# A causal mask made by TensorE ahead of the exponential, in the place of zeroing by GpSimd behind it

**Trace summary.** The page is one execution under the profiler, slowest core; times in us unless marked ns, Lnnn a source line. Parts: engine busy times, 40 slices in busy tenths (PEclk is TensorE's granted clock), DMA queues, the critical chain, the costliest instruction groups (busy, mean ns, idle before and its releaser), DMA issues. The chain is left out here.

```text
span 6077.6 us, 155124 instructions
## 1 busy us (share of the span) xinstructions
PE 5275.7 (87%) x45964; PEld 2025.5 (33%) x45964; DVE 4965.0 (82%) x9349; ACT 4071.7 (67%) x8263; POOL 1244.8 (20%) x2868
## 2 busy tenths in 40 slices
PE   7978888888888887888868999999999999999787
PEld 4642222222222222555532222222222222222366
DVE  5547777777777775899989999999999999999366
ACT  3427677777776776222227999999989999999511
POOL 0003333333333333566540000000000000000022
PEclk9988788988888888888878999999999999999989
DMA  5541111111111111544430011111111101110266
GB/s 160 187 141 44 55 55 55 55 55 55 55 55 55 52 54 42 152 133 134 133 93 25 28 31 34 34 34 34 34 34 34 33 29 33 33 34 29 84 195 188
DMA packets 378442, 424.91 MB, mean 70 GB/s; under 512 B 114992, under 2 KB 276304, under 8 KB 377584
## 3 DMA queue, kind: packets, MB, share of 16 engines
q1 hardware_dynamic: 377584, 414.38, 23.0%
HBM read 233.73 MB, written 178.26 MB: 68 GB/s over the span
## 5 line engine op out<-in xcount | busy, mean ns | idle before, releaser
L1201 DVE TENSOR_REDUCE b_bank_max<-b_scores 128x2 f32<-128x1024 f32 x2048 | 2340.6, 1213 | 141.8 <-PE b_scores L1044 101.8
L1151 ACT ACTIVATE b_probs<-b_scores_t 128x512 f32<-128x512 f32 x4096 | 2226.5, 596 | 258.1 <-PE b_scores_t L1057 215.8
L1151 ACT ACTIVATE a_probs<-a_scores_t 128x512 f32<-128x512 f32 (+3 forms) x3072 | 1342.3, 490 | 607.7 <-PE a_scores_t L1057 578.1
L1079 PE MATMUL b_out_acc<-b_probs,b_v_ones 128*32 128x256 f32 x16384 | 1335.8, 397 | 53.6 <-ACT b_out_tile L1134 50.5
L1195 DVE CUSTOM_DVE_ANT_0 a_added<-a_scores,hide 128x128 bf16<-128x128 f32 (+3 forms) x2048 | 903.2, 486 | 281.6 <-PE a_scores L1044 247.7
L1079 PE MATMUL a_out_acc<-a_probs,a_v_ones 128*32 128x256 f32 (+1 forms) x10240 | 872.6, 417 | 28.9 <-ACT a_probs L1151 26.6
L1044 PE MATMUL b_scores<-b_k_ops,b_q_ops 48*128 48x512 f16 x4096 | 806.6, 391 | 75.9 <-DVE b_bank_max L1201 59.5
L1057 PE MATMUL b_scores_t<-b_q_ops,b_k_ops 50*128 50x512 f16 x4096 | 812.3, 393 | 61.2 <-issue 47.3
L1201 DVE TENSOR_REDUCE a_bank_max<-a_scores 128x2 f32<-128x1024 f32 x512 | 626.0, 1223 | 174.1 <-PE a_scores L1044 168.5
L993 POOL TENSOR_SCALAR_AFFINE_SELECT a_probs<-a_probs 128x128 f32<-128x128 f32 x2048 | 583.9, 294 | 865.5 <-ACT a_probs L1151 832.4
L1044 PE MATMUL a_scores<-a_k_ops,a_q_ops 48*128 48x512 f16 (+3 forms) x3072 | 546.8, 371 | 174.9 <-DVE a_bank_max L1195 87.3
(11 more groups left out here) (119 smaller groups left out, 4288.0 us busy)
## 6 DMA issues: line engine op xcount, KB each, us to landing
t_x_tile<-in_x SPq DMA_DIRECT2D x64, 512.0 KB, 5.4
attended_a<-a_out_tile SPq DMA_DIRECT2D x64, 512.0 KB, 3.5
attended_b<-b_out_tile SPq DMA_DIRECT2D x64, 512.0 KB, 2.7
a_q_ops<-q_parts_a SPq DMA_DIRECT2D x384, 64.0 KB, 2.4
a_k_ops<-k_parts_a SPq DMA_DIRECT2D x384, 64.0 KB, 2.4
b_q_ops<-q_parts_b SPq DMA_DIRECT2D x384, 64.0 KB, 2.1
q_parts_a<-t_part SPq DMA_DIRECT2D x128, 128.0 KB, 3.3
k_parts_a<-t_part SPq DMA_DIRECT2D x128, 128.0 KB, 2.3
```

Of the source, the lines that this page charges most:

```text
L1079: mm = nc.tensor.matmul(out_acc[32 * j:32 * j + 32, a:z], v_ones[g][:, i, j % KH, :], probs[n % NB_BUF][:, j, a - first:z - first], start= ...
L1151: nc.scalar.activation(probs[n % NB_BUF][:, j, 0:hi - lo], scores_t[(G * NB * g + x) % ST][:, 0:hi - lo], ACT.Exp, scale=unscale[G * g + j ...
L1201: ins = nc.vector.tensor_reduce(dst, bank[:, :, 0:hi - lo], AX.X, ALU.max)
```

**Timings so far.**

| | before |
|---|---|
| time, median of 3 runs | 6078.97 us (6076.21 to 6088.72) |
| profiled execution: its time, its span | 6079.27 us, 6077.6 us |
| TensorE matmul (PE) busy | 5275.7 us, 87% |
| VectorE (DVE) busy | 4965.0 us, 82% |
| ScalarE (ACT) busy | 4071.7 us, 67% |
| GpSimd (POOL) busy | 1244.8 us, 20% |
| L993, zeroing by GpSimd, x2048 | 583.9 us, 294 ns each |
| granted TensorE clock, 1200 to 1600 us | 0.87 of full |

**Reference program.**

```python
attn = jnp.einsum('bhqd,bhkd->bhqk', q, k) * scale
causal = jnp.triu(jnp.ones((t, t), dtype=bool), k=1)
attn = jnp.where(causal, -jnp.inf, attn)
attn = jax.nn.softmax(attn, axis=-1)
out = jnp.einsum('bhqk,bhkd->bhqd', attn, v)
```

**Change tried.** For a diagonal block, four more matmuls per pair of heads add a table to the transposed scores in their bank, ahead of the exponential. The table, `later`, holds -3.0e38 where a key lies behind its query, and `pick` is the identity, cut in two halves of 64 rows; each side of the operands holds both halves. The first half needs 64 columns, the second 128. GpSimd's zeroing and the wait for it go. The tables are made by GpSimd in the weights phase. `TINY`, a lower bound of norms of the weights, changes from 1e-18 to 1e-15.

```diff
-TINY = 1e-18
+TINY = 1e-15
+NEVER = -3.0e38
...
+                for m in range(2):
+                    nc.gpsimd.memset(const["later"][:, m, :], 0.0).then_inc(laid, 1)
+                    nc.gpsimd.memset(const["pick"][:, m, :], 0.0).then_inc(laid, 1)
+                pool.wait_ge(laid, 4)
+                for side in range(2):
+                    rows = slice(SIDE * side, SIDE * (side + 1))
+                    for m in range(2):
+                        later, pick = const["later"][rows, m, :], const["pick"][rows, m, :]
+                        nc.gpsimd.affine_select(out=later, in_=later, compare_op=ALU.is_ge, fill=NEVER,
+                                                base=-SIDE * m, pattern=[[1, P]], channel_multiplier=-1)\
+                            .then_inc(laid, 1)
...
-                def hide_later_keys(b, g, blocks):
-
-                    for n in blocks:
-                        if DIAGONAL[n]:
-                            for j in range(G):
-                                pool.wait_ge(probs_ready, G * (NB * (b * NG + g) + n) + j + 2)
-                                apart(pool, const["spare"])
-                                diagonal = probs[n % NB_BUF][:, j, 0:P]
-                                nc.gpsimd.affine_select(out=diagonal, in_=diagonal,
-                                                        compare_op=ALU.is_ge, fill=0.0, base=0, pattern=[[1, P]],
-                                                        channel_multiplier=-1).then_inc(hidden, 1)
...
-                                              start=True, stop=True)
+                                              start=True, stop=True, skip_group_check=DIAGONAL[n])
+                    for m in range(2 if DIAGONAL[n] else 0):
+                        for side in range(2):
+                            rows = slice(SIDE * side, SIDE * (side + 1))
+                            cols = slice(0, SIDE * (m + 1))
+                            mm = nc.tensor.matmul(scores_t[(G * NB * g + first + side) % ST][:, cols],
+                                                  const["pick"][rows, m, :], const["later"][rows, m, cols],
+                                                  start=False, stop=True, skip_group_check=True)
                     mm.then_inc(scores_t_ready, 2)
...
-                        if DIAGONAL[n]:
-                            pe.wait_ge(hidden, G * (ND * group + sum(DIAGONAL[:n + 1])))
```

More of the change, by code:

```diff
@@ L107, in weights_phase @@
         step, lora_done = sem("quant_step"), sem("lora_done")
+        laid = sem("laid")
         ones_ready, squared, summed = sem("ones_ready"), sem("squared"), sem("summed")
@@ L140, in _ @@
                                         fill=1.0, base=0, pattern=[[-1, P]], channel_multiplier=1).then_inc(built, 1)
+                for m in range(2):
[9 more added lines that the diff above has]
+                            .then_inc(laid, 1)
+                        nc.gpsimd.affine_select(out=pick, in_=pick, compare_op=ALU.not_equal, fill=1.0,
+                                                base=SIDE * m, pattern=[[-1, P]], channel_multiplier=1)\
+                            .then_inc(laid, 1)
+                pool.wait_ge(laid, 12)
                 nc.gpsimd.affine_select(out=const["hide"][:, BANK - P:], in_=const["hide"][:, BANK - P:],
@@ L840, in attention_phase @@
     DIAGONAL = [causal and lo == P * i for h, i, lo, hi in BLOCKS]
-    ND = sum(DIAGONAL)
     HEAD_START = U // 2
@@ L891, in attention_phase @@
         if causal:
-            hidden = sem("hidden")
             added = [sb(f"added{k}", [P, BANK], BF16) for k in range(2 * SM)]
@@ L1012, in window @@
                 def window(b, g, last):
-                    hide_later_keys(b, g, range(NB // 2))
                     if not last:
@@ L1018, in window @@
                         split_maxima(b + (g + 1) // NG, (g + 1) % NG)
-                    hide_later_keys(b, g, range(NB // 2, NB))
                 for g in range(NG):
@@ L1023, in _ @@
                 split_maxima(0, 0)
-                hide_later_keys(0, 0, range(NB // 2))
                 split_maxima(0, 1)
-                hide_later_keys(0, 0, range(NB // 2, NB))
                 with pool.Fori(0, BATCH - 1) as b:
@@ L1234, in build @@
                  "ident": sb("ident", [P, P]),
-                 "hide": sb("hide", [P, BANK], BF16), "unscale": sb("unscale", [P, 2, H]),
+                 "hide": sb("hide", [P, BANK], BF16), "later": sb("later", [P, 2, P], BF16),
+                 "pick": sb("pick", [P, 2, P], BF16), "unscale": sb("unscale", [P, 2, H]),
                  "shift": sb("shift", [2, 2 * T], F16)}
```

**Outcome.** New time over old: 1.0074, so slower.

The change makes the kernel slower by 0.74%: 6130.8 us median of 6 runs (6117.83 to 6146.76) against 6083.85 us, a ratio of 1.0074 with a 95% interval of 1.0051 to 1.0097. The profiled execution has a span of 6131.8 us, 54.2 us more than before.

What follows compares the result with a forecast made beforehand. The prediction saw no engine full, the first attention paced by a loop between TensorE and ScalarE: 6079 + 125 for masks - 70 for GpSimd's zeroing, about 6134 us, 8 in 10 between 6050 and 6220.

Steps and rivals of the forecast that it cites:

- 125 us for mask matmuls in the loop of TensorE and ScalarE: First attention: mask matmuls lengthen 16 rounds in each of 64 groups, 133 us, of which about 125 us stay.
- 70 us for GpSimd's wait: Value matmuls' weight loads: removing their wait for GpSimd saves up to 73 us over 64 groups, counted as 70.
- "within 0.2%": Whole kernel: the time changes by no more than 0.2% either way; chance 0.12.
- setting up the tables costs little: Mask constants, set up ahead of everything: claimed to cost little, with no figure given.
- the 56.0 us in 1500: Value matmuls' weight loads waiting for GpSimd: 1.14 us a group, 73 us for 64 groups if all real.
- 0.13 us a round: Score-exponential loop: mask columns stream in about 0.08 us, plus half a weight-load pair not hidden, 0.13 us in all.
- the 0.05 us that was added for weight loads: Mask matmuls in a round: a pair of weight loads takes 0.10 us, half of one taken as not hidden.
- its other side: Masks fill TensorE's waits for ScalarE or keep the clock up: about 6010 us; faster by over 0.2% got 0.26.
- two narrow exponentials to fill much less than a round of 0.78 us: First attention, 256-column rounds: ScalarE's two exponentials fill much less than the 0.78 us round.

**Why the prediction was right in its time and wrong in its terms.**

The forecast was slower, 6134 us, from 125 us for mask matmuls in the loop of TensorE and ScalarE less 70 us for GpSimd's wait. Measured were 6130.8 us. The agreement is chance: both terms were too large, and the term that made the loss was not in the sum. With its loop at a better place the changed kernel took 6079.43 us, which still lies in the stated range of 6050 to 6220 us, but is the outcome "within 0.2%" that was given 0.12.

**The main cause, which was missing.** The kernel is slower because TensorE's loop over the groups now begins at an unlucky place in its instruction stream. At each of 14 returns TensorE runs 14 instructions and then waits a second time, 2.5 us, 35.5 us in all, while instructions are loaded. With 32 idle instructions ahead of the loop of the changed kernel this pause went and the time fell to 6079.43 us, 0.9985 of before (0.9962 to 1.0007), with every mask in place. With 122 ahead of the loop of the kernel before, the same pause came, 34.2 us in 14 returns, again behind 14 instructions and with no mask matmul at all. Its time rose to 1.0052 (1.0026 to 1.0078), but more than half of that, 18 us, is the 122 instructions themselves. So the place as the cause of the pause is shown from both sides, and what it costs in time from the first alone. The step that failed is the assumption, not even written down, that code costs only what it executes; the prediction said that setting up the tables costs little and went no further.

The Trainium skill, "Runtime: NRT & Kernel Launch", section "Instruction fetch mechanics", says that instructions are refilled in blocks of 16 KiB, 256 instructions, one after the other, and that a taken branch to a block that isn't there stops the engine for a load. The packets of 16.4 KB and the pause at every return agree. It also says that crossing a block's boundary is mostly hidden; here it is not, right behind a branch: the pause is 2.1 to 2.8 us. That the loop's beginning lies 14 instructions ahead of such a boundary is an inference from these packets and from the moved loops; no trace names the address.

Moving the loop shortened the causal attention by 59.6 us, and the pauses do not account for all of it: the second ones went, 35.5 us, but those that stayed grew, and the idle instructions wait 4.3 us once, so that all such waits fell from 78.5 to 56.1 us. A further part may be the clock. Over 450 to 2350 us the granted clock is 0.88 with the second pause,

```profile
450.00:2350.00 1900.00, 1589.59 (x19096) 540.65 (x19096) 1416.13 (x4447) 1297.28 (x2985) 80.53 (x239) 0.88 0.18 52
```

and 0.91 without it, which at the levels of 1.2 and 2.4 GHz is 456 us against 342 us at the lower one. In the kernel before the second pause also went with a lower clock, 0.84 instead of 0.86, but there second pauses and increments, 52 us, already cover the 47.5 us by which the causal attention grew. How the loss divides between pauses and clock stays open.

**GpSimd's wait, 70 us forecast.** The prediction took the 56.0 us in 1500 for a gain in full. Without any mask the kernel gained 22 us (10 to 34). The step that failed is to count a wait as lost time without asking what comes next: the same weight loads, released by GpSimd before, then waited for ScalarE, 60.9 us instead of 23.6, and for nothing that the profile shows, 210.4 us instead of 188.5. All their waits are 271.3 us in 1500, against 268.1 before. Which wait gave the 22 us stays open. With the masks in place GpSimd's zeroing cost some 45 us, but give or take 20, so that it may not have been dearer there.

**The masks, 125 us forecast.** That they stand in the loop and lengthen it was right; the size of 0.13 us a round was not. Scores to exponential grew from 0.33 to 0.41 us in a round of 256 columns, which is what the streaming of the mask columns was put at, so the 0.05 us that was added for weight loads does not show: 82 us in 1024 rounds are left. A second set of masks cost 92 to 100 us, in that order of size. The first one cost less: some 32 us with GpSimd's zeroing still there, give or take 15, and 0.21% or 13 us without it, with an uncertainty of about 18. The likeliest reason is one that the prediction named only for its other side: with the first set the granted clock of 450 to 2350 us rises from 0.85 to 0.91, which is 570 us against 342 us at the lower level. What these 228 us are worth is not settled. A straight-line fit of the 63 distances between groups on the time at the lower level gives 0.43 us for each microsecond, in the trace without any mask as in the one with one set and the loop moved; where the groups with a return of the loop are left out, it gives 0.21 and 0.14. By that estimate 228 us are worth anything from 30 to 100 us, and the 50 to 69 us that seem to be paid back lie inside. With the second set the clock rose no further (0.90), and its price was paid in full. This is argued from the rows; no run held the clock fixed. Nor is it settled how much of a set's price is the length of the loop and how much TensorE's time: serial masks outside the loop cost 79 us too.

One reading of the prediction was too generous as well. It took two narrow exponentials to fill much less than a round of 0.78 us, but a pair of 256 columns takes 0.66 us, so that ScalarE is nearly full in such a round.

So the change by itself, its loop in a better place, is worth -0.15% with an interval that holds zero: the masks cost about what GpSimd's zeroing did.

**What to carry to other kernels.**

After any change in the number of instructions, compare the "issue" waits at a loop's return with those of before; if a second one has come a few instructions in, move the loop by some idle instructions before judging the change, and take off what these cost (0.15 us each here, once). Do not add up a wait's total as its price: look at what the same instruction waits for once that releaser is gone. And when two terms give the measured sum, run each alone; here the sum was right and both were wrong.

**What the runs showed that was not expected.**

- 32 semaphore increments ahead of a loop made the changed kernel some 54 us faster; 122 made the kernel before 32 us slower (18 of them the increments, 0.15 us each).
- With small matmuls between scores and exponential the granted clock of 450 to 2350 us was 0.91, without them 0.85. More of them, a second set, did not raise it further (0.90), and as many of them outside that loop left it at 0.87.
- Taking away an engine that other instructions waited 56.0 us for left the sum of their waits as it was, 271.3 us against 268.1.
